# Four of 36 probability tiles of each head split by GpSimd and transposed by DMA in one attention, and queries kept in SBUF

### What is the reference?

```python
x = x + L0(x)   # attention, cosine: q, k l2-normed; bias from a small network over distance; causal
x = x + L1(x)   # mixture of experts, 8 experts and a shared one
x = x + L2(x)   # attention, plain; bias read from a 16x1024x1024 input; causal, key mask
x = x + L3(x)   # attention as L0, with its own weights

def attention(x):                                # 16 heads of 64, one shared k and v of 64
    q, (k, v) = ln(x) @ Wq, split(ln(x) @ Wkv)   # x is 1024 x 256, after each a null key and value is put in front
    sim = q @ k.T * scale + bias                 # masked: causal, keys
    return ln(softmax(sim) @ v @ Wout)
```

### What does the change do?

In the first attention (`DIRECT` is 1 there) the first group of a head, which is its four-tile row, isn't turned by TensorE nor split by ScalarE and VectorE. GpSimd multiplies the row by the scale in place, copies it to float16 and subtracts that to get the rest; SyncE then issues eight DMA transposes of 128x128 float16 tiles, SBUF to SBUF. In all attentions the turned queries stay in SBUF, in the memory of the output `O`, and no longer go through DRAM; the lower half alone is copied, per head, to the second operand `q2`. In the plain attention the projected pairs are staged in three buffers and placed by DMA. The rounding of the output weights moves from one ScalarE instruction to eight of GpSimd, in all attentions.

```diff
-def attend(nc, keep, tag, cosine, bias, bias_sb, bias_in, qT_dram, first_q, q_stored, split, load_next, own=False):
+def attend(nc, keep, tag, cosine, bias, bias_sb, bias_in, q2_of, split, load_next, own=False):
+    DIRECT = 1 if cosine and not own else 0
+    TURNED = GROUPS - DIRECT
+    straight = [sb(f"straight{n}", [P, ONE_BANK], F16) for n in range(2 * DIRECT)]
+    flipped = [[sb(f"flipped{n}_{b}", [P, ONE_BANK], F16) for n in range(2)] for b in range(2 * DIRECT)]
...
         def load_q(u):
...
-            sp.dma_start(q1[b], qT_dram[u, :, 0:RQ * P]).then_inc(q_in[b], 16)
-            sp.dma_start(q2[b][0:DH, :], qT_dram[u, 0:DH, 0:RQ * P]).then_inc(q_in[b], 16)
+            sp.dma_start(q2[b][0:DH, :].rearrange("p (t n) -> p t n", n=P), qT[0:DH, 0:RQ, u, :]).then_inc(q_in[b], 16)
+        def flip(u):
+            b = u % 2
+            sp.wait_ge(halved_lo, u + 1)
+            wait(sp, pv_done, (u - 2) * GROUPS + 1)
+            for half in range(2):
+                for j in range(4):
+                    sp.dma_start(flipped[b][half][:, j * P:(j + 1) * P], straight[half][:, j * P:(j + 1) * P],
+                                 transpose=True).then_inc(flip_in[b], 16)
+        if DIRECT:
+            flip(0)
         for u in range(2, H):
             load_q(u)
             load_bias(...)
             load_next(sp, u - 2)
+            if DIRECT:
+                flip(u - 1)
...
         def turn(u, i):
+            if i < 4 * DIRECT:
+                return
...
         def weigh(u, g):
...
-            wait(pe, lo_ready, count(u, GROUPS, g + 1))
+            if g < DIRECT:
+                pe.wait_ge(flip_in[u % 2], (u // 2 + 1) * 16 * 8)
+                hi_of, lo_of = flipped[u % 2]
+            else:
+                pe.wait_ge(lo_ready, no(u, g) + 1)
+                hi_of, lo_of = pT_hi[g_slot(u, g)], pT_lo[g_slot(u, g)]
...
         def split(u, g):     # on VectorE and on ScalarE
+            if g < DIRECT:
+                return
...
-            if u == SPLIT_OUT and g == 0:
-                a.wait_ge(out_in, 32)
-                a.activation(W_hi[:, :, :], W[:, :, :], ACT.Copy).then_inc(w_hi, 1)
...
+        def halve(u):        # on GpSimd
+            row = prob[u % 2][:, 0:ONE_BANK]
+            wait(pool, exp_done, count(u, RQ, 1))
+            if u > 0:
+                pool.wait_ge(flip_in[(u - 1) % 2], ((u - 1) // 2 + 1) * 16 * 8)
+            pool.tensor_scalar(row, row, P_SCALE, None, ALU.mult).then_inc(halving, 1)
+            pool.wait_ge(halving, 2 * u + 1)
+            pool.tensor_copy(straight[0][:, :], row).then_inc(halving, 1)
+            pool.wait_ge(halving, 2 * u + 2)
+            pool.tensor_tensor(straight[1][:, :], row, straight[0][:, :], ALU.subtract).then_inc(halved_lo, 1)
         for u in range(H):
             if not own:
                 subtract(u)
+                if DIRECT and u + 1 < H:
+                    halve(u + 1)
...
             denominators(u)
...
+                pool.tensor_copy(W_hi[:, j, :], W[:, j, :]).then_inc(w_hi, 1)
+                pool.wait_ge(w_hi, j + 1)
```

In the projections (the plain one, then the emptying of the transposed queries in the cosine one):

```diff
-                        if j > 0:
-                            sp.dma_start(qT_dram[2 * j + n, at_row:at_row + DH, :], rows).then_inc(q_stored[0], 16)
-                            continue
-                        sp.dma_start(q1[at_row:at_row + DH, n, :], rows).then_inc(first_in, 16)
+                        sp.dma_start(qT[at_row:at_row + DH, :, 2 * j + n, :],
+                                     rows.rearrange("p (t n) -> p t n", n=P)).then_inc(placed[j % STAGES], 16)
...
         def empty(t):
             a.wait_ge(turned[0], 1 + t + 1)
-            wait(a, q_stored[t % 2], t // 2 * 16)
             heads = tr16[:, 0, :].rearrange("p (a n) -> p a n", n=P)
-            a.activation(q1[:, :, at(t, P)], heads[:, 0:2, :], ACT.Copy)
-            a.activation(q2[0:DH, :, at(t, P)], heads[0:DH, 0:2, :], ACT.Copy)
-            a.activation(qTs[t % 2][:, 0:HALF, :], heads, ACT.Copy).then_inc(emptied[0], 1)
+            if t == NQ - 1:
+                a.activation(q2[0:DH, :, at(t, P)], heads[0:DH, 0:2, :], ACT.Copy)
+            a.activation(qT[:, t, 0:HALF, :], heads, ACT.Copy).then_inc(emptied[0], 1)
```

More of the change, by code:

```diff
@@ L60 @@
 V_SCALE = float(2 ** 14)
+STAGES = 3
 def wait(eng, sem, value):
@@ L621, in bias_tables, with project @@
     sc.close(keep["border"])
-def project(nc, keep, tag, cosine, prepared, qT_dram, first_q, q_stored, load_first, load_second):
+def project(nc, keep, tag, cosine, prepared, q2, staged, load_first, load_second):
     tiles = NQ = NT
@@ L646, in project @@
     xT = sb("xT", [P, KD, NQ * P])
-    q1, q2 = first_q
+    qT = keep["qT"]
     k_raw = sb("k_raw", [P, NT, DH])
@@ L685, in project @@
         QR = xT_k[:, :, :].bitcast(F16).rearrange("p a (h n) -> p a h n", n=P)
-        qTs = [keep["O"][:, n, :].bitcast(F16).rearrange("p (h n) -> p h n", n=P) for n in range(2)]
+        first_in = sem("first_in")
         q_product, q_taken, sq_ready, ss_ready, nrm_ready, qn_ready, q_hi, q_lo, null_sum, chain = (
@@ L692, in project @@
         xT_k = xT
-        pair_hi, pair_lo = ([keep["O"][:, j, :].bitcast(F16)[:, half * S:(half + 1) * S] for j in range(PAIRS)]
-                            for half in range(2))
+        pair_hi, pair_lo = ([staged[:, j % STAGES, half, :] for j in range(PAIRS)] for half in range(2))
+        placed = keep["placed"]
         pair_ps = [q_ps[:, :], tr_ps[:, 0:2, :].rearrange("p a n -> p (a n)")]
@@ L707, in _ @@
         if cosine:
[L708 to L712, removed]
+            for t in range(NQ - 1):
+                sp.wait_ge(emptied[0], 1 + (t + 1))
+                sp.dma_start(q2[0:DH, :, at(t, P)], qT[0:DH, t, 0:2, :]).then_inc(first_in, 16)
+            sp.wait_ge(first_in, 16 * (NQ - 1))
         else:
@@ L722, in _ @@
                         rows = half[j][n * DH:(n + 1) * DH, :]
-                        if j > 0:
-                            sp.dma_start(qT_dram[2 * j + n, at_row:at_row + DH, :], rows).then_inc(q_stored[0], 16)
-                            continue
-                        sp.dma_start(q1[at_row:at_row + DH, n, :], rows).then_inc(first_in, 16)
-                        if half is pair_hi:
+                        sp.dma_start(qT[at_row:at_row + DH, :, 2 * j + n, :],
+                                     rows.rearrange("p (t n) -> p t n", n=P)).then_inc(placed[j % STAGES], 16)
+                        if j == 0 and half is pair_hi:
                             sp.dma_start(q2[0:DH, n, :], rows).then_inc(first_in, 16)
                 load_second(sp, j)
-            sp.wait_ge(first_in, 16 * 6)
+            sp.wait_ge(first_in, 16 * 2)
+            sp.wait_ge(placed[0], 64)
     @block.gpsimd
@@ L845, in empty @@
             v.wait_ge(turned[1], 1 + t + 1)
-            wait(v, q_stored[t % 2], t // 2 * 16)
-            v.tensor_copy(qTs[t % 2][:, HALF:H, :], tr16[:, 1, :].rearrange("p (a n) -> p a n", n=P)).then_inc(emptied[1], 1)
+            v.tensor_copy(qT[:, t, HALF:H, :], tr16[:, 1, :].rearrange("p (a n) -> p a n", n=P)).then_inc(emptied[1], 1)
         def null_scores(t):
@@ L859, in pair_low @@
             v.wait_ge(pair_split, j + 1)
+            wait(v, placed[j % STAGES], j // STAGES * 64)
             v.scalar_tensor_tensor(out=pair_lo[j], in0=pair_ps[j % 2], scalar=Q_SCALE, in1=pair_hi[j],
@@ L951, in empty @@
             a.wait_ge(turned[0], 1 + t + 1)
-            wait(a, q_stored[t % 2], t // 2 * 16)
             heads = tr16[:, 0, :].rearrange("p (a n) -> p a n", n=P)
-            a.activation(q1[:, :, at(t, P)], heads[:, 0:2, :], ACT.Copy)
-            a.activation(q2[0:DH, :, at(t, P)], heads[0:DH, 0:2, :], ACT.Copy)
-            a.activation(qTs[t % 2][:, 0:HALF, :], heads, ACT.Copy).then_inc(emptied[0], 1)
+            if t == NQ - 1:
+                a.activation(q2[0:DH, :, at(t, P)], heads[0:DH, 0:2, :], ACT.Copy)
+            a.activation(qT[:, t, 0:HALF, :], heads, ACT.Copy).then_inc(emptied[0], 1)
         def pair_high(j):
             a.wait_ge(pair_product, j + 1)
+            wait(a, placed[j % STAGES], j // STAGES * 64)
+            if j == STAGES:
+                a.wait_ge(first_in, 16 * 2)
             a.activation(pair_hi[j], pair_ps[j % 2], ACT.Copy, scale=Q_SCALE).then_inc(pair_split, 1)
@@ L1089, in project, with project_own @@
     sc.close(keep["border"])
-def project_own(nc, keep, tag, prepared, qT_dram, first_q, q_stored, load_first):
+def project_own(nc, keep, tag, prepared, q2, load_first):
     tiles = NT + OT
@@ L1152, in _ @@
         load_first(sp)
[L1153 to L1157, removed]
     @block.gpsimd
@@ L1441, in attend, with queries_placed @@
     plan = OWN_ROWS if own else FULL
-    q1 = [first_q[0][:, b, 0:RQ * P] for b in range(2)]
-    q2 = [first_q[1][:, b, 0:RQ * P] for b in range(2)]
+    qT = keep["qT"]
+    q2 = [q2_of[:, b, 0:RQ * P] for b in range(2)]
     unscale = 1.0 / (COSINE_Q * COSINE_K) if cosine else -1.0
[L1446 to L1452, removed]
```

(82 more changed lines are left out.)

### What did one profiled run look like?

The page is one execution under the profiler, slowest core; times in us unless marked ns, Lnnn a source line. Parts: engine busy times, 40 slices in busy tenths (PEclk is TensorE's granted clock), DMA queues, the critical chain, the costliest instruction groups (busy, mean ns, idle before and its releaser), DMA issues.

```text
span 885.7 us, 21915 instructions; the slowest of 8 cores (875.5 to 885.7 us)
## 1 busy us (share of the span) xinstructions
PE 795.9 (90%) x8207; PEld 604.8 (68%) x8207; DVE 725.6 (82%) x1594; ACT 587.1 (66%) x1276; POOL 252.1 (28%) x444
## 2 busy tenths in 40 slices
PE   5878889999999989889998989999999989776995
PEld 2425546788888869567885468788888877444774
DVE  8746878999999978776686469999999969574995
ACT  2336769999999965221104269999999942455993
POOL 1900001234443323190000003233443317001551
PEclk9779999999999999999999989999999999988999
DMA  5002234455533100200003749989888320126750
GB/s 133 0 10 47 71 96 120 115 133 137 134 83 84 48 1 1 59 2 1 0 1 107 217 113 267 260 216 251 227 251 229 96 57 1 48 58 162 146 136 13
DMA packets 75818, 91.45 MB, mean 103 GB/s; under 512 B 31620, under 2 KB 53024, under 8 KB 75712
## 3 DMA queue, kind: packets, MB, share of 16 engines
q1 hardware_dynamic: 74672, 89.00, 38.7%
q10 hardware_dynamic: 1040, 1.05, 0.5%
HBM read 79.89 MB, written 9.35 MB: 101 GB/s over the span
## 4 chain that ended last, share of the span: by engine, by line
PE 48%; DVE 28%; issue 11%; ACT 7%; DMA 3%; SPq 1%; PEldq 0%; DVEq 0%; POOL 0%; ACTq 0%; PEld 0%; POOLq 0%
PE L2a_t_ps L1575 7%; DVE L0a_pT_lo L1635 7%; DVE L0a_prob L1626 4%; PE L_py L2068 3%; PE L2a_s_ps L1559 3%; PE L2a_s_ps L1563 3%; PE L2a_o_ps L1591 2%; PE L2a_o_ps L1593 2%; PE L2a_o_ps L1592 2%; PE L2p_q_ps L1059 2%; PE L3a_t_ps L1575 1%; PE tables_scale_ps L573 1%; PE L2p_tr_ps L1059 1%; DMA L_bias<-table 1%; DVE X L1908 1%
## 5 line engine op out<-in xcount | busy, mean ns | idle before, releaser
L1626 DVE CUSTOM_DVE_ANT_0 L2a_prob<-L2a_s_ps,L_bias,NS 128x512 f32<-128x512 f32 (+7 forms) x128 | 101.4, 811 | 5.8 <-PE L2a_s_ps L1563 4.5
L1626 DVE CUSTOM_DVE_ANT_0 L0a_prob<-L0a_s_ps,L_bias,NS 128x512 f32<-128x512 f32 (+7 forms) x128 | 101.4, 812 | 2.7 <-PE L0a_s_ps L1563 2.7
L1664 ACT ACTIVATE L2a_prob<-L2a_prob,L2a_ext 128x512 f32<-128x512 f32 (+7 forms) x128 | 98.9, 774 | 5.6 <-DVE L2a_ext L1626 5.6
L1664 ACT ACTIVATE L0a_prob<-L0a_prob,L0a_ext 128x512 f32<-128x512 f32 (+7 forms) x128 | 99.0, 775 | 3.5 <-DVE L0a_ext L1626 3.4
L1575 PE MATMUL L2a_t_ps<-ident,L2a_prob 128*128 128x128 f32 x576 | 100.7, 280 | 0.5 <-ACT L2a_prob L1664 0.5
L1575 PE MATMUL L0a_t_ps<-ident,L0a_prob 128*128 128x128 f32 x576 | 100.5, 280 | 0.6 <-ACT L0a_prob L1664 0.6
L1635 DVE SCALAR_TENSOR_TENSOR L0a_pT_lo<-L0a_t_ps,L0a_pT_hi 128x512 f16<-128x512 f32 x144 | 94.9, 686 | 2.8 <-ACT L0a_pT_hi L1673 2.7
L1635 DVE SCALAR_TENSOR_TENSOR L2a_pT_lo<-L2a_t_ps,L2a_pT_hi 128x512 f16<-128x512 f32 x144 | 94.8, 685 | 2.7 <-ACT L2a_pT_hi L1673 2.5
L1673 ACT ACTIVATE L2a_pT_hi<-L2a_t_ps 128x512 f16<-128x512 f32 x144 | 83.3, 591 | 2.4 <-PE L2a_t_ps L1575 1.3
L1673 ACT ACTIVATE L0a_pT_hi<-L0a_t_ps 128x512 f16<-128x512 f32 x144 | 82.0, 588 | 1.0 <-PE L0a_t_ps L1575 0.2
L1575 PEld LDWEIGHTS L0a_t_ps<-ident,L0a_prob 128*128 128x128 f32 x576 | 64.8, 141 | 6.2 <-ACT L0a_prob L1664 1.6
(11 more groups left out here) (508 smaller groups left out, 2402.8 us busy)
## 6 DMA issues: line engine op xcount, KB each, us to landing
L_bias<-table SPq DMA_DIRECT2D x32, 512.0 KB, 5.4
L_bias<-in_fside_16xSxS SPq DMA_DIRECT2D x16, 512.0 KB, 8.7
L_first_q<-qT SPq DMA_DIRECT2D x28, 256.0 KB, 3.1
L_bias<-in_fside_16xSxS SPq DMA_DIRECT2D x16, 448.0 KB, 7.3
L_bias<-in_fside_16xSxS SPq DMA_DIRECT2D x16, 384.0 KB, 8.9
qT<-O SPq DMA_DIRECT2D x10, 512.0 KB, 3.8
L_bias<-in_fside_16xSxS SPq DMA_DIRECT2D x16, 320.0 KB, 5.7
L_bias<-in_fside_16xSxS SPq DMA_DIRECT2D x16, 256.0 KB, 4.8
```

Source lines behind the costliest of these rows:

```text
L1626: v.tensor_tensor_reduce(out=prob[par][:, at:at + n], in0=score_tile(p), in1=src, scale=unscale, scalar=NS[:, u, r:r + 1], op0=ALU.add, op ...
L1664: a.activation(prob[par][:, at:at + n], prob[par][:, at:at + n], ACT.Exp, bias=ext[par][:, r:r + 1], scale=-1.0, accum_out=rsum[u % 3][:, ...
```

### What were the times without the change?

| | |
|---|---|
| time of the three runs | 887.6, 905.98, 911.47 us (median 905.98) |
| the profiled execution's own time | 887.56 us |
| span of its slowest core | 885.7 us |
| busy: PE, DVE, ACT, POOL | 795.9, 725.6, 587.1, 252.1 us |
| chain that ended last | PE 48%, DVE 28%, issue 11%, ACT 7% |

### What was expected?

It took TensorE, VectorE and ScalarE, all nearly fully busy in the first attention, as the bound. From 887.6 us, +32 us for the net wait, less 10 us elsewhere, gave 910 us, with 868 to 945 holding it 8 times in 10.

### What happened to the run time?

Change in run time: +20.2%.

The changed kernel took 1077.24 us (median of 4 runs, 1062.92 to 1082.48) against 898.31 us of the kernel before; the ratio is 1.202, 95% interval 1.173 to 1.231. Timed again beside the experiments it took 1076.35 us against 892.26 us, ratio 1.209 (1.202 to 1.217). The profiled execution took 1080.05 us, with a span of 1078.2 us on its slowest core.

The account below looks back on a forecast made before the run.

Parts of the forecast that it names:

- The price of an issue: SyncE's queue, first attention: eight transfers issued one after another, 0.33 us each, up to 0.58 in other stages; 3.6 us booked.
- The landing: First attention: the last of the eight transfers lands about 2 us later, added after all issues.
- The wait per head: First attention: 9 us chain, 5.6 us gap, about 1 less without the removed group; 2 us a head net, +32 us.
- The GpSimd passes: First attention: three passes over 128x512 per head, 1.04 to 1.3 us each, 3.3 us in the chain.
- The savings: First attention: removed transposes, ScalarE copy and VectorE subtraction save 0.45 to 0.65 us a head, 7 to 10 us in all.
- the rounding of the output weights and the queries in SBUF: Rounding off ScalarE in three attentions, no DRAM round trip of queries: 5 to 8 us saved for both.

### Why was the prediction wrong?

It got the place and the direction right and the size wrong by a factor of eight: the kernel became slower by 184 us (1.209 times, 1076.35 against 892.26 us), not by 22 (from 887.6 to 910 us). The two terms of its sum that failed by most are these: the price of a transposing issue, and the wait that a chain too long leaves per head.

**The main cause.** A head's direct group is tied in a loop: exponential of its row, three GpSimd passes, eight transposing DMA issues one after the other on SyncE's queue, landing, multiplication by TensorE, and only behind that the next head's exponential. In the trace of the changed kernel this is 3.5 us of GpSimd, 9.8 us of issues, 1.3 us to the multiplication, and 7.4 to 8.8 us to the next exponential; the median head takes 22.8 us instead of 11.5, and 16 times the difference is 181 us. With the direct group alone undone the kernel took 888.73 us against 888.43 us of the kernel before. With the transfers alone taken out, the GpSimd passes kept and the tiles left unturned, it took 883.53 us. So the transfers, waited for in order, are the loss.

**The price of an issue: wrong, 1.2 us and not 0.33 to 0.58 us.** The prediction priced the eight transposing issues by the plain ones of the old trace, 3.6 us in all. They took 9.8 us. With plain copies of the same tiles, which leave them unturned, an issue took 0.59 us and the kernel 984.66 us (one run), 96 us over the kernel before timed beside it, so the transposing form is worth about 88 us. With four transposing issues instead of eight the head fell from 22.8 to 18.9 us and the kernel took 1003.47 and 1033.4 us. The landing, forecast at 2 us on top of all issues, measured 2.3 us from the last issue's start, so that TensorE began 1.3 us after its end; for plain copies it was 1.9 us. The Trainium skill says on its page "Advanced Engine Details and Errata", section "X-Bar Transpose (TRN2)": "TRN2 transpose DMAs are as fast as regular DMAs". The landings here nearly agree with it; the issues, 1.2 against 0.59 us, don't, and they decide.

**The wait per head: wrong, it doesn't shrink.** The prediction found a chain of 9 us for a gap of 5.6 us, 4.6 without the removed group, and of the missing 4 us it booked only 2 us a head, net, since the engines would make up a part by having run ahead. That TensorE, held up, would starve both splitting engines was right. The run with plain copies has nearly the chain that was forecast, 9.8 us in the median, and its head took 17.6 us: 6.1 us more, three times the 2 us that were booked, 96 us in all. With the transfers left out TensorE came to the group after 5.4 us and the rest of the head took 6.1 us. So with plain copies 9.8 - 5.4 = 4.4 us are the missing time in full, and the other 1.6 us stand in the rest, 7.7 us at a granted clock of 0.87. Nothing is made up, because what starts the next chain lies behind the wait of this one: a head lasts as long as its chain and the rest of the loop (9.8 + 7.7 us, and in the changed kernel 14.6 + 8.3 us).

**The GpSimd passes: right in sum, not one by one.** They were forecast at 1.04 to 1.3 us each and took 1.50, 0.61 and 1.16 us; that these make the 3.3 us forecast is luck. Without transfers TensorE never waited for them.

**The savings: wrong.** 7 to 10 us were forecast for the group left out, if nothing waits. With the transfers out TensorE never waited for GpSimd, and a head still took 11.53 us: in place of its subtraction VectorE waited 0.55 us a head for ScalarE, whose copy stood behind an exponential that had waited 0.45 us for VectorE. The kernel took 883.53 us against 888.43, ratio 0.996 (0.993 to 0.999), a gain that isn't in the heads. Work taken from three saturated engines that follow one fixed, interleaved order didn't shorten the round here; a new order was not tried. For the rounding of the output weights and the queries in SBUF 5 to 8 us were forecast, and together, with the direct group undone, they brought nothing (ratio 0.998, 0.994 to 1.003): the head of the rounding did fall from 13.2 to 11.5 us and the first attention ended 3.6 us earlier in the mean of the cores, but the plain attention's start waited 10.1 us for SyncE instead of 3.5, and the transfers that place its queries land after 5.1 us instead of 2.8. That these cancel is read from two traces; neither was tried alone. The sum also took 10 us off for these two, more than their own 5 to 8, though the saving of the group was already in the net wait.

**Left out: the clock.** With TensorE idle for about 9 us a head, the granted clock in that attention was 0.80 in place of 1.00, a mix of the two levels 2.4 and 1.2 GHz; four transposes behind the wait took 0.91 us where they took 0.47 with the clock up. With 36 multiplications of zeros in each wait the clock was 0.97 and the kernel 21 to 25 us faster (1046.71 and 1053.27 us beside 1067.36, 1074.91 and 1077.79), so this second cost is about an eighth of the loss.

### What carries over to other kernels?

When work is moved from a saturated engine to a side path, write down the whole loop: what must end before the side path of the next round may start. If the start lies behind the wait, the round lasts as long as the side path plus the rest, and the other engines can't catch up. Starting the side path one round earlier would move its start ahead of the wait; that was not tried here. Price a DMA form by a row of the same form, its issue time on the queue times the number of issues; if the trace has no such row, the range must be wide enough for a multiple.

### What did the runs show of the hardware?

- A transposing DMA of one 128x128 float16 tile within SBUF held SyncE's queue 1.20 us in the median of 128 issues, a plain copy of the same tile 0.59 us; eight one after the other took 9.8 and 5.8 us. From issue to landing 2.3 and 1.9 us. The Trainium skill's page "DMA: Bandwidth & Descriptors", section "Rules for kernel authors", advises to join small transfers, as under 64 KB one pays mostly overhead; these tiles are 32 KB each, and in both runs the issues outlast the landing.
- GpSimd's multiplication by a constant, float32 in place over 128x512, took 1.50 us, longer than the subtraction of two operands (1.16 us) and the cast to float16 (0.61 us).
- 36 multiplications of zeros, 7.9 us of TensorE in each head's wait, moved the granted clock from 0.79 to 0.97 and took 21 to 25 us off the time.
